# First normalisation tile by tile between statistics and encoder, and small sorts in wide operations

## The edit

The square root, the scale and the normalised row are now made per tile, with the root and the row on ScalarE. The encoder is begun when four tiles are in XT; the transposes of the other six stand behind the column blocks 0, 1, 2, 4 and 5. VectorE goes from the last tile's statistics straight back to the sort, and the edge records move to a region of their own. Sorts with fewer than 128 columns (pairs and tokens) make their one-hot rows with one broadcast operation, and their positions with an addition and a multiplication over all groups. Semaphore counts of the later stages are shifted accordingly.

```diff
+LN1_AFTER = {0: (4, 5), 1: (6,), 2: (7,), KE: (8,), KE + 1: (9,)}
...
-        e_rec = XN[:, 1, 0:2 * ET].rearrange("p (t c) -> p t c", c=2)
-        e_at = XN[:, 1, 2 * ET:3 * ET].bitcast(I32)
+        e_rows = place("e_rows", "b2", [P, 3 * ET])
+        e_rec = e_rows[:, 0:2 * ET].rearrange("p (t c) -> p t c", c=2)
+        e_at = e_rows[:, 2 * ET:3 * ET].bitcast(I32)
...
             sp.wait_ge(scattered, 16 * SCATTERED)
+            sp.wait_ge(t_full, T_LN1 + 2 * NT)
             sp.dma_start(l_part, list_dram[0:P * SLOTS, :].rearrange("(p s) c -> p s c", s=SLOTS)).then_inc(list_in, 16)
...
-            def transpose_x(base):
-                for m in range(NT):
-                    pe.wait_ge(xn_ready, (base_ln[base]) * NT + m + 1)
-                    row = XN[:, m % 2, :]
-                    for j in range(2):
-                        transpose4(base + 2 * m + j, [row[:, (4 * j + q) * P:(4 * j + q + 1) * P] for q in range(4)])
-            base_ln = {T_LN1: 0, T_LN3: 2}
...
-            transpose_x(T_LN1)
+            def transpose_x1(tiles):
+                for m in tiles:
+                    pe.wait_ge(xn_ready, m + 1)
+                    for j in range(2):
+                        transpose4(T_LN1 + 2 * m + j, [XN[:, m % 2, (4 * j + q) * P:(4 * j + q + 1) * P] for q in range(4)])
+            transpose_x1(range(4))
...
+                    transpose_x1(LN1_AFTER.get(q, ()))
...
-            def take_xT(base):
-                for m in range(NT):
-                    for j in range(2):
-                        n = base + 2 * m + j
-                        act.wait_ge(t_full, n + 1)
-                        copy(XT[:, 4 * j:4 * j + 4, m * P:(m + 1) * P],
-                             t_bank[n % 2][:].rearrange("p (q n) -> p q n", q=4)).then_inc(t_read, 1)
-            def roots(n):
-                act.wait_ge(stats_ready, n)
-                nc.scalar.activation(std[:], mv[:, :, 1], ACT.Sqrt, bias=eps[:]).then_inc(std_ready, 1)
-            roots(1)
-            take_xT(T_LN1)
+            def tile_root(m, base):
+                act.wait_ge(x_tile_ready, base + m + 1)
+                nc.scalar.activation(std[:, m:m + 1], mv[:, m, 1:2], ACT.Sqrt, bias=eps[:]).then_inc(std_tile_ready, 1)
+            def tile_scaled(row, m, base):
+                act.wait_ge(rstd_tile_ready, base + m + 1)
+                nc.scalar.activation(row, X[:, m, :], ACT.Identity, scale=rstd[:, m:m + 1], bias=nmr[:, m:m + 1]).then_inc(xn_ready, 1)
+            def tile_norm(row, m, base):
+                tile_root(m, base)
+                tile_scaled(row, m, base)
+            def norm1(m):
+                if m >= 2:
+                    act.wait_ge(t_full, T_LN1 + 2 * m - 2)
+                tile_scaled(XN[:, m % 2, :], m, 0)
+            def take_x1(m):
+                for j in range(2):
+                    n = T_LN1 + 2 * m + j
+                    act.wait_ge(t_full, n + 1)
+                    copy(XT[:, 4 * j:4 * j + 4, m * P:(m + 1) * P],
+                         t_bank[n % 2][:].rearrange("p (q n) -> p q n", q=4)).then_inc(t_read, 1)
+            for m in range(3):
+                tile_root(m, 0)
+            norm1(0)
+            tile_root(3, 0)
+            norm1(1)
+            for m in range(4):
+                tile_root(m + 4, 0)
+                take_x1(m)
+                if m < 2:
+                    norm1(m + 2)
+            tile_root(8, 0)
+            tile_root(9, 0)
+            norm1(4)
+            norm1(5)
...
+                    for m in LN1_AFTER.get(q, ()):
+                        take_x1(m)
+                        if m + 2 < NT:
+                            norm1(m + 2)
...
-            def normalise(n, base):
-                dve.wait_ge(std_ready, n)
-                link(v.reciprocal(rstd[:], std[:]))
-                for m in range(NT):
-                    if m >= 2:
-                        dve.wait_ge(t_full, base + 2 * m - 2)
-                    v.tensor_scalar(XN[:, m % 2, :], X[:, m, :], mv[:, m, 0:1], rstd[:, m:m + 1],
-                                    ALU.subtract, ALU.mult).then_inc(xn_ready, 1)
+            def tile_scale(m, base):
+                dve.wait_ge(std_tile_ready, base + m + 1)
+                link(v.reciprocal(rstd[:, m:m + 1], std[:, m:m + 1]))
+                v.scalar_tensor_tensor(nmr[:, m:m + 1], mv[:, m, 0:1], -1.0, rstd[:, m:m + 1], ALU.mult, ALU.mult).then_inc(rstd_tile_ready, 1)
             def sort(key, groups, cols, onehot, cum, pos, bank, full, tmp, far, between=lambda: None, rows=P, least=0):
                 gs = slice(0, groups)
-                for g in range(groups):
-                    last = v.tensor_scalar(onehot[:, g * cols:(g + 1) * cols], key, float(g), None, ALU.is_equal)
+                shape = [P, groups, cols]
+                by_group = lambda ap: ap.rearrange("p (g t) -> p g t", t=cols)
+                wide = cols < P
+                if wide:
+                    last = v.tensor_tensor(by_group(onehot), key.unsqueeze(1).broadcast_to(shape),
+                                           iota_free[:, gs].unsqueeze(2).broadcast_to(shape), ALU.is_equal)
+                else:
+                    for g in range(groups):
+                        last = v.tensor_scalar(onehot[:, g * cols:(g + 1) * cols], key, float(g), None, ALU.is_equal)
                 link(last)
                 link(v.tensor_tensor_scan(cum, onehot, onehot, 0.0, ALU.add, ALU.max))
...
-                for g in range(groups):
-                    part = slice(g * cols, (g + 1) * cols)
-                    last = v.scalar_tensor_tensor(onehot[:, part], cum[:, part], pre[:, 3, g:g + 1], onehot[:, part], ALU.add, ALU.mult)
-                v.scalar_tensor_tensor(tmp, key, float(groups), far, ALU.is_ge, ALU.mult)
-                link(last)
+                if wide:
+                    v.scalar_tensor_tensor(tmp, key, float(groups), far, ALU.is_ge, ALU.mult)
+                    link(v.tensor_tensor(by_group(cum), by_group(cum), pre[:, 3, gs].unsqueeze(2).broadcast_to(shape), ALU.add))
+                    link(v.tensor_tensor(onehot, cum, onehot, ALU.mult))
+                else:
+                    for g in range(groups):
+                        part = slice(g * cols, (g + 1) * cols)
+                        last = v.scalar_tensor_tensor(onehot[:, part], cum[:, part], pre[:, 3, g:g + 1], onehot[:, part], ALU.add, ALU.mult)
+                    v.scalar_tensor_tensor(tmp, key, float(groups), far, ALU.is_ge, ALU.mult)
+                    link(last)
                 link(v.tensor_reduce(pos, onehot.rearrange("p (g t) -> p t g", t=cols), AX.X, ALU.add))
...
-                    last = ln_stats(m)
-                last.then_inc(stats_ready, 1)
-                normalise(1, T_LN1)
+                    ln_stats(m).then_inc(x_tile_ready, 1)
+                    if m >= 1:
+                        tile_scale(m - 1, 0)
+                tile_scale(NT - 1, 0)
...
-            dve.wait_ge(t_full, T_LN1 + 2 * NT)
...
```

More of the change, by code:

```diff
@@ L513, in build @@
         score_kept, SCORED = csum_read, 2 * NT
-        score_full, FULL_SCORES = stats_ready, 1
+        score_full, FULL_SCORES = stats_ready, 0
         score_read, SCORES_READ = gate_exp_in, 1
@@ L669, in _ @@
                 if m >= 4:
-                    sp.wait_ge(x_tile_ready, NT + m - 3)
+                    sp.wait_ge(x_tile_ready, 2 * NT + m - 3)
                 rows = slice(m * P, m * P + rows_of(m))
@@ L682, in _ @@
             for m in range(NT):
-                sp.wait_ge(x_tile_ready, NT + m + 1)
+                sp.wait_ge(x_tile_ready, 2 * NT + m + 1)
                 sp.dma_start(x3_dram[m * P:(m + 1) * P, :], X[:, m, :]).then_inc(x3_stored, 16)
@@ L1524, in agg_high @@
                 copy(agg_h[:, m % 2, :, :], t_bank[(T_AGG + m) % 2][:].rearrange("p (q n) -> p q n", q=4)).then_inc(xh_ready, 1)
[L1526 to L1531, removed]
             def piece_h(k):
@@ L1544, in _ @@
                 if 1 <= m <= NT:
-                    tile_norm(ln2_rows[:, m - 1, :], m - 1, 0)
+                    tile_norm(ln2_rows[:, m - 1, :], m - 1, NT)
                 if m >= 2:
@@ L1601, in _ @@
                         act.wait_ge(t_full, T_LN3 + 2 * m - 2)
-                    tile_norm(XN[:, m % 2, :], m, NT)
+                    tile_norm(XN[:, m % 2, :], m, 2 * NT)
                 if m == NT + 1:
@@ L1735, in norm4 @@
                     act.wait_ge(xn_stored, 16 * (NT + m))
-                tile_norm(XN[:, m % 2, :], m, 2 * NT)
+                tile_norm(XN[:, m % 2, :], m, 3 * NT)
                 act.wait_ge(xn_ready, 3 * NT + m + 1)
@@ L2060, in agg_low @@
                 second_part(agg_l[:, m % 2, :, :], agg_h[:, m % 2, :, :], T_AGG + m, (xh_ready, m + 1))
[L2062 to L2066, removed]
             def keep_route(g):
@@ L2086, in _ @@
                 ln_stats(m).then_inc(x_tile_ready, 1)
-                tile_scale(m, 0)
+                tile_scale(m, NT)
                 if m == NT - 2:
@@ L2217, in _ @@
```

(6 more changed lines are left out.)

## What the kernel has to compute

```python
# block 1: x is 1250 x 1024
xn = (x - mean(x)) / sqrt(var(x) + 1e-5)
h = sigmoid(xn @ wenc.T + benc)                    # the encoder, 1024 -> 500
h2 = h @ conv_weight
agg = segment_sum(h2[src] * edge_weight, dst)      # 21250 edges, 1250 nodes
x = x + (agg + h @ lin_weight.T) @ wdec.T + bdec
# block 2: x += two of 4 experts per node, chosen by top_k(xn @ wr + br)
# block 3: x += relational graph convolution with 8 relations and a gate
# block 4: x += one of 8 experts per node, argmax(xn @ gate_w.T + gate_b + expert_bias)
```

## Baseline

| | |
|---|---|
| measured time, three runs | 2575.3 us median (2569.67 to 2577.67) |
| profiled execution | 2585.56 us, span 2583.7 us |
| TensorE busy | 2395.8 us (93%) |
| VectorE busy | 1577.1 us (61%) |
| ScalarE busy | 907.5 us (35%) |
| GpSimd busy | 885.0 us (34%) |
| chain that ended last, by engine | PE 78%, DMA 9%, DVE 7% |
| mean granted TensorE clock | 0.969 |

### One profiled run, no edit

The page is one execution under the profiler, slowest core; times in us unless marked ns, Lnnn a source line. Parts: engine busy times, 40 slices in busy tenths (PEclk is TensorE's granted clock), DMA queues, the critical chain, the costliest instruction groups (busy, mean ns, idle before and its releaser), DMA issues.

```text
span 2583.7 us, 29088 instructions
## 1 busy us (share of the span) xinstructions
PE 2395.8 (93%) x9625; PEld 1695.4 (66%) x9625; DVE 1577.1 (61%) x2426; ACT 907.5 (35%) x1610; POOL 885.0 (34%) x843
## 2 busy tenths in 40 slices
PE   5998998969999979999999999999989998977997
PEld 3553333734444458788888888888778786856885
DVE  8736777522142377645546545558889898766555
ACT  2012222311111233322221221228879895533233
POOL 1767775001111035655610000024446551113443
PEclk9999999979999989999999999999999998988998
DMA  4027676173332265453353353368778785457864
GB/s 154 1 67 207 204 208 182 75 281 116 101 125 98 80 214 221 169 200 128 129 207 138 126 191 142 114 212 262 238 243 297 280 299 193 143 180 286 313 223 169
DMA packets 195723, 466.10 MB, mean 180 GB/s; under 512 B 29352, under 2 KB 30152, under 8 KB 195608
## 3 DMA queue, kind: packets, MB, share of 16 engines
q1 hardware_dynamic: 101192, 219.34, 24.5%
q0 software_dynamic: 64272, 190.20, 23.0%
q10 hardware_dynamic: 30144, 55.12, 5.7%
HBM read 370.23 MB, written 99.96 MB: 182 GB/s over the span
## 4 chain that ended last, share of the span: by engine, by line
PE 78%; DMA 9%; DVE 7%; issue 3%; POOL 2%; ACT 1%; DVEq 0%; SPq 0%; ACTq 0%; POOLq 0%
PE pair L1291 8%; PE pair L1292 8%; PE pair L1293 8%; PE pair L1171 6%; PE pair L1191 6%; PE pair L1078 3%; PE pair L1309 3%; PE pair L1312 3%; PE pair L1329 3%; PE pair L1330 3%; PE pair L1331 3%; PE pair L1057 2%; PE pair L1039 2%; DMA tok_raw<-in_L_ffn_w 2%; DMA XT<-h_rows,l_src 2%
## 5 line engine op out<-in xcount | busy, mean ns | idle before, releaser
L1470 ACT ACTIVATE sq_h<-quad 128x512 fp32r<-128x512 f32 x196 | 123.0, 634 | 453.5 <-PE pair L1293 448.8
L929 POOL DMA_INDIRECT rows_y<-y_rows,l_row x184 | 208.2, 1132 | 202.0 <-PE pair L1312 174.8
L1291 PE MATMUL pair<-sq_h,xh 128*128 128x512 f32 x700 | 273.3, 390 | 2.9 <-DVE sq_l L2267 2.9
L1292 PE MATMUL pair<-sq_h,xl 128*128 128x512 f32 x700 | 272.9, 390 | 0.0
L1293 PE MATMUL pair<-sq_l,xh 128*128 128x512 f32 x700 | 272.8, 390 | 0.0
L2355 DVE SCALAR_TENSOR_TENSOR low_y<-rows_y,l_inv,high_y 128x1024 fp32r<-128x1024 f32 x184 | 234.0, 1283 | 41.4 <-ACT high_y L1470 41.2
L1470 ACT ACTIVATE high_y<-rows_y,l_inv 128x1024 fp32r<-128x1024 f32 x184 | 210.4, 1144 | 35.0 <-PE pair L1312 24.4
L906 POOL DMA_INDIRECT inv_ring<-inv_count,at_ring x184 | 190.9, 1038 | 70.8 <-issue 52.5
L869 POOL DMA_INDIRECT XT<-h_rows,l_src x184 | 178.2, 969 | 68.8 <-issue 48.7
L2267 DVE TENSOR_TENSOR sq_l<-quad,sq_h 128x512 fp32r<-128x512 f32 x196 | 131.4, 696 | 97.6 <-ACT sq_h L1470 96.8
L1078 PE MATMUL pair<-XT,XN 128*128 128x504 f32 x368 | 187.9, 634 | 0.0
(11 more groups left out here) (371 smaller groups left out, 5053.1 us busy)
## 6 DMA issues: line engine op xcount, KB each, us to landing
quad<-in_L_gnn_weight SPq DMA_DIRECT2D x28, 1024.0 KB, 5.5
xh<-sum_parts SPq DMA_DIRECT2D x14, 1280.0 KB, 7.3
xl<-sum_parts SPq DMA_DIRECT2D x14, 1280.0 KB, 11.3
y_rows<-u ACTq DMA_DIRECT2D x70, 256.0 KB, 2.3
tok_raw<-in_L_ffn_w SPq DMA_DIRECT2D x8, 2048.0 KB, 14.4
tok_raw<-in_L_ffn_w SPq DMA_DIRECT2D x16, 1024.0 KB, 14.6
exp_bg<-bias_gelu_rows SPq DMA_DIRECT2D x23, 512.0 KB, 4.9
x_rows<-X SPq DMA_DIRECT2D x20, 512.0 KB, 6.7
```

What stands on the lines that cost most here:

```text
L929: pool.indirect_dma_start(rows_y[s % RING1][:], None, y_rows, bass.IndirectOffsetOnAxis(ap=l_row8[:, s:s + 1], axis=0)).then_inc(y_in[s % ...
L1291: mm(o, high[:, k, :], sq_h[:, k, :], start=(k == 0), stop=False)
L1292: mm(o, low[:, k, :], sq_h[:, k, :], start=False, stop=False)
L1470: return nc.scalar.activation(dst, src, func, **kw)
```

## Measured

The kernel now needs 0.52% less time.

The changed kernel takes 2561.77 us (median of 20 runs, 2554.99 to 2580.68) against 2576.22 us (median of 20 runs, 2565.58 to 2589.63) measured beside it. The ratio is 0.9948, with a 95% interval of 0.9932 to 0.9965: about 13.4 us less, 9.0 to 17.5 by the interval.

A forecast was written before the change was run, and what follows sets the result against it. The prediction took VectorE and ScalarE, not TensorE, to set the opening's pace. About 10 us from an earlier gather, 1.5 from the small sorts and a little from TensorE's restart made about 12 us less: 2563 us, range 2555 to 2571.

The forecast's parts named there:

- the opening: Stage up to the first gather of node rows: the gather was to start about 10 us sooner.
- the small sorts: Sorts of tokens and pairs: wide operations replacing many small ones were to save about 1.5 us on the path.
- TensorE's restart: Before the gathers: a shorter idle stretch might spare a little of TensorE's slow restart, about 0.5 us.
- The later of the product's last store and the edge list gates the gather: End of the opening: both delays reach the first gather at 197.85 us, and the later one decides its start.
- The encoder starts 13.2 us earlier and gives about 7 back: Opening, TensorE: four tiles copied by about 30 us start the encoder; transposes and a copy wait cost 8.2 us back.
- The decoder load gets out of the store's way: Before the first gather: the load now precedes the product's last store, which should land in 2.5 us instead of 6.
- The sort, and with it the list, comes 9.6 us earlier: Opening, VectorE: about 1.4 us a tile for statistics and 0.4 for small operations bring the edge sort 9.6 us forward.
- The way to lose, ScalarE holding TensorE at each of twelve column blocks,: Encoder: ScalarE's single queue holds TensorE 2 to 3 us a block, giving 2590 us; chance of slower 0.04.

## Afterwards

### Why the prediction was right

The forecast was about 12 us less, 2563 us: 10 from the opening, 1.5 from the small sorts, a little (about 0.5) from TensorE's restart. Measured were 2561.77 us, about 13.4 us less (9.0 to 17.5). The mechanism held. That the sum comes so close is in part luck: the opening gave 1.5 us more than its 10, the other two terms 1.2 us less than their 2.

The main cause is that the first gather of node rows starts at 186.31 us instead of 197.85, and what stands behind it is shifted by those 11.54 us. Of these, 7.95 us are the product's last store, issued that much earlier, and 3.6 us its quicker landing. The median time less the start of the first gather, for six kernels (gather from the one profiled execution of each):

| kernel | first gather, us | median, us | difference, us | store's landing, us | load ahead of store by, us |
|---|---|---|---|---|---|
| before | 197.85 | 2576.22 | 2378.4 | 6.33 | 4.25 |
| before, with the wide sorts | 197.96 | 2572.49 | 2374.5 | 5.83 | 4.25 |
| early encoder, sort held back 13.5 us | 200.48 | 2575.15 | 2374.7 | 2.06 | 9.09 |
| changed, decoder load behind the product | 193.21 | 2570.55 | 2377.3 | 7.41 | 0.64 |
| early sort, encoder after all ten tiles | 191.54 | 2566.56 | 2375.0 | 2.06 | 12.46 |
| changed | 186.31 | 2561.77 | 2375.5 | 2.73 | 7.67 |

The gathers lie 14.2 us apart, the differences 3.8 us (4.7 if the kernel before is taken by its 31 runs beside the experiments, 2577.05 us). "Landing" is from the issue of the product's last store to the issue of the next load that waits for it.

Point by point:

- **The later of the product's last store and the edge list gates the gather, and the sum goes by the store.** Right. The list was finished 5.7 us before the gather in the kernel before and in the changed kernel. With the sort early and the encoder begun only after all ten tiles, the list was ready at 181.7 us and the gather waited until 191.54 us, 0.8 us behind the load that also waits for the store.
- **The encoder starts 13.2 us earlier and gives about 7 back** (8.2 us for six tiles of transposes and a wait, less about 1 us of waiting for the list's first column). Measured 13.97 us earlier (29.26 for 43.23 us). From there to the issue of the last store TensorE needs 153.52 us instead of 147.50, so 6.0 us went back: about 5.2 to the six tiles (0.87 us each, where the forecast had 1.1) and 1.8 to one wait for ScalarE, less 1.05 us of waiting for the first column of the list, which is gone. The last store goes out 7.95 us earlier, where the forecast had about 6.
- **The decoder load gets out of the store's way.** Right, and a third of the gain: 3.6 of 11.54 us. The table's last columns show it as a graded effect: with the 2 MB load 0.6 us ahead of the store, the store takes 7.41 us; 4.25 ahead, 5.8 to 6.3; 7.67 ahead, 2.73; 9 or more ahead, 2.06. The Trainium skill, "DMA: Bandwidth & Descriptors", section on queues, rings and completion order, says that each DMA engine takes turns, packet by packet, between the queues that have work for it. The trace agrees that a store on ScalarE's queue is held up by a load on SyncE's, and adds the size: 256 KB needed up to 5.35 us more beside the load (7.41 for 2.06). That the load is the cause is shown by the changed kernel with only the load's issue moved, to 0.64 us ahead of the store: 2.73 us became 7.41, the gather came 6.90 us later (2.2 of them by a later store), and the kernel took 2570.55 us.
- **The sort, and with it the list, comes 9.6 us earlier.** It resumed 11.27 us earlier. What this is worth is where the forecast was thin: it took the encoder's lead as the gain and the sort as its companion. Each was then tried without the other. With the sort early and the encoder begun only after all ten tiles, the kernel took 2566.56 us (ratio 0.9955, 0.9929 to 0.9981) and the gather came 6.31 us earlier than in the kernel before: 4.27 by the landing, as the decoder load that follows the list's return went out sooner, and 2.05 by an earlier store. With the encoder early and the sort held back by fills, so that it resumed at 43.62 us, 2.3 us later than in the kernel before, the kernel took as long as the one before (2575.15 us, ratio 1.0008, 0.9979 to 1.0038) and the gather came 2.63 us later than there, because TensorE stood 12.8 us in the third column block, where the first column of the list is wanted. So the early encoder needs the early sort, while the sort by itself gives more than half of the 11.54 us.
- **The small sorts give 1.5 us.** Mis-sized: 0.84 us by the trace, 0.58 for the tokens and 0.26 for the pairs. The second half of the token sort did shrink from eight operations of 1.21 us to two of 0.23 and 0.24. But between its halves VectorE makes two pieces of a weight, which wait for ScalarE and, through it, for a weight load; what the one-hot step saved (0.68 to 0.23 us) was waited out there: from the operation before the pieces to the one after them VectorE takes 2.14 us in place of 1.65. With the wide sorts alone the kernel's ratio was 0.9979 (0.9945 to 1.0013), too little to be told from none.
- **A shorter idle stretch spares some of TensorE's slow restart.** Not seen. TensorE's idle stretch before the first matmul of the gathered rows did get shorter, from 11.42 to 7.96 us, but the slow matmuls behind it lasted 5.0 us in the kernel before (201.48 to 206.50 us, granted clock 0.56) and 5.6 us in the changed one (190.08 to 195.64 us, 0.51). The stretch from the first gather to the end of the slots took 244.49 us, and 244.65 before, at a granted clock of 0.98 in both.
- **The way to lose, ScalarE holding TensorE at each of twelve column blocks,** did not come about. TensorE's only waits for ScalarE from the encoder's start on are 0.8 us at the start and 1.8 us between the first two blocks. Each later stop transposes one tile into banks that had been emptied during a block of some 7 us or more.

What the measured 13.4 us hold beyond 11.54 and 0.84, about 1 us, is within the interval; its cause stays open.

### What to carry to other kernels

Where two engines feed one stretch (here columns of a list between the matmuls of the encoder), starting the one earlier that already waits for the other only moves its wait: here the encoder begun 14 us earlier without an earlier list stood 12.8 us for the first column, and the kernel was no faster. Find the first place where they meet, and bring both forward. And follow what an earlier event lets go: here a 2 MB load, ordered behind the list, left the shared DMA engines before the store on the path needed them, which was worth 3.6 us that no instruction on the path shows. If a store gates the next stage, look at which loads are in flight beside it, and put them clearly ahead of it (here 9 us for a load of 2 MB) or, which was not tried here, behind its landing.

### What was not expected

A 256 KB store that took 2.06 us with no large load beside it took 7.41 us when a 2 MB load was issued 0.64 us ahead of it. That load took 8.9 us, so the small transfer was done less than 1 us before the large one. And the last stage is uneven: between the profiled executions it took 249.1 us in the kernel before and 234.2 in the changed one, at granted clocks of 0.93 and 0.97, while the medians, less the first gather, agree within 3.8 us over six kernels. One profile of each kernel would have put the gain at 28 us.
